# Rows of 640 keys in pieces of 384 and 256 columns, and a step time for each place in the attention's order

## The diff under test

Two parts. The first moves the scores of a row of 640 keys by 128 columns within their two PSUM banks, so that its pieces are 384 and 256 columns wide where they were 512 and 128; the other rows are cut as before. The second replaces one delay for each kind of work by one for each place: of a job in its head, of a pair of jobs, of a chunk, of an output tile in its group. In several groups the new delays are measured from another step than the old ones.

```diff
-AFTER_SCORES = dict(minimum=0.8, exponential=1.24, split_high=2.06, split_low=2.28)
-TURN_PROBS = 2.44
-VALUES = 8.04
-AFTER_VALUES = dict(invert_sums=1.21, outputs_norm=1.63, outputs_add=0.63)
-TURN_STEPS = (6.26, 6.09)
-AFTER_TURN = dict(outputs_high=0.27, outputs_low=0.95)
-Q_STEPS = (0.84, 2.95)
-AFTER_QUERIES = dict(queries_raw=0.13, queries_swap=0.31, queries_turn=0.13)
-O_STEPS = (3.4, 6.23)
-AFTER_OUTPUT = dict(output_add=1.26, output_store=1.5)
-FOLD_STEP = 1.03
-AFTER_FOLD = dict(fold_high=0.17, fold_low=1.03, fold_store=1.5)
+TILE_STEPS = dict(
+    minimum=(-0.42, 0.23, -0.49, -0.82, -0.61, 0.21, 0.36, -0.25),
+    exponential=(1.61, 0.97, 2.03, 1.52, 0.64, 0.37, 0.38, 0.66),
+    split_high=(2.23, 2.11, 2.24, 1.55, 1.33, 0.95, 1.8, 1.91),
+    split_low=(1.76, 0.79, 1.91, 2.55, 2.14, 1.75, 1.71, 1.18),
+)
+PAIR_STEPS = dict(
+    invert_sums=(8.23, 6.95, 9.18, 8.45),
+    turn_probs=(5.23, 4.33, 2.66, 2.07),
+    values=(8.8, 7.92, 8.73, 8.35),
+    outputs_norm=(9.66, 10.06, 9.24, 9.25),
+)
+CHUNK_STEPS = dict(outputs_add=(14.98, 13.21))
+ROW_STEPS = dict(
+    outputs_turn=(14.61, 14.2),
+    outputs_high=(14.56, 14.28),
+    outputs_low=(14.46, 15.23),
+)
+QUERY_STEPS = dict(
+    queries=(0.39, 2.76),
+    queries_raw=(0.5, 3.53),
+    queries_swap=(-0.19, 5.42),
+    queries_turn=(6.59, 7.15),
+)
+OUTPUT_STEPS = dict(
+    output=(12.97, 15.02, 20.12, 22.27, 28.99, 31.31, 37.63, 38.22),
+    output_add=(13.13, 15.43, 21.15, 23.0, 28.63, 30.85, 37.39, 38.77),
+)
...
+def first_col(j):
+    return P if (j + 1) * P % CW == P and j else 0
+
 def halves(j):
-    width = (j + 1) * P
-    return [(c, min(CW, width - c)) for c in range(0, width, CW)]
+    first, width = first_col(j), (j + 1) * P
+    ends = sorted({0, width} | {c - first for c in range(CW, first + width, CW)})
+    return [(c, end - c) for c, end in zip(ends, ends[1:])]
...
     def scores_of(self, i):
-        return self.s_ps[i % NS][:, 0:(JOBS[i][1] + 1) * P]
+        j = JOBS[i][1]
+        return self.s_ps[i % NS][:, first_col(j):first_col(j) + (j + 1) * P]
...
     for i in range(NJ):
         at(i, "scores", i)
-        then(i, AFTER_SCORES, i)
+        then(i, TILE_STEPS, i % JT, i)
     for u in range(NJ // 2):
-        at(2 * u + 1 + TURN_PROBS, "turn_probs", u)
-        step = 2 * u + 1 + VALUES
-        at(step, "values", u)
...
+        then(2 * u + 1, PAIR_STEPS, u % 4, u)
+    for k in range(NJ // 4):
+        then(4 * k + 3, CHUNK_STEPS, k % 2, k)
+        if k // 2 % 2:
+            then(4 * k + 3, ROW_STEPS, k % 2, k // 4, k % 2)
...
     def scores(i):
-        s = M.s_ps[i % NS]
+        s = M.scores_of(i)
```

More of the change, by code:

```diff
@@ L40 @@
 CW = 512
-AFTER_SCORES = dict(minimum=0.8, exponential=1.24, split_high=2.06, split_low=2.28)
-TURN_PROBS = 2.44
-VALUES = 8.04
-AFTER_VALUES = dict(invert_sums=1.21, outputs_norm=1.63, outputs_add=0.63)
-TURN_STEPS = (6.26, 6.09)
-AFTER_TURN = dict(outputs_high=0.27, outputs_low=0.95)
-Q_STEPS = (0.84, 2.95)
-AFTER_QUERIES = dict(queries_raw=0.13, queries_swap=0.31, queries_turn=0.13)
-O_STEPS = (3.4, 6.23)
-AFTER_OUTPUT = dict(output_add=1.26, output_store=1.5)
-FOLD_STEP = 1.03
-AFTER_FOLD = dict(fold_high=0.17, fold_low=1.03, fold_store=1.5)
+TILE_STEPS = dict(
[10 more added lines that the diff above has]
+)
+CHUNK_STEPS = dict(
+    outputs_add=(14.98, 13.21),
+)
[13 more added lines that the diff above has]
+    output_add=(13.13, 15.43, 21.15, 23.0, 28.63, 30.85, 37.39, 38.77),
+)
+FOLD_STEPS = dict(
+    fold_values=(1.56, 0.95),
+    fold_high=(0.94, 0.98),
+    fold_low=(1.46, 0.41),
+)
+QUERIES_LOAD, OUTPUT_LOAD, FOLD_STORE = 6.54, 41.67, 5.15
+VALUES_LOAD = (3.0, 1.74)
+OUTPUT_STORE = (17.4, 24.37, 25.94, 26.01, 36.32, 37.12, 39.08, 49.46, 1.5)
+LAST_OUTPUT = dict(output=(0.0,), output_add=(1.26,))
 END_STEP, END_EVERY = 16.49, 3.75
@@ L460, in at, with then @@
         turns.append((step, len(turns), turn))
-    def then(step, delays, *which):
-        for what, delay in delays.items():
-            at(step + delay, what, *which)
+    def then(step, delays, place, *which):
+        for what, places in delays.items():
+            at(step + places[place], what, *which)
     for i in range(NJ):
         at(i, "scores", i)
-        then(i, AFTER_SCORES, i)
+        then(i, TILE_STEPS, i % JT, i)
     for u in range(NJ // 2):
-        at(2 * u + 1 + TURN_PROBS, "turn_probs", u)
-        step = 2 * u + 1 + VALUES
-        at(step, "values", u)
[L473 to L482, removed]
+        then(2 * u + 1, PAIR_STEPS, u % 4, u)
[3 more added lines that the diff above has]
+            then(4 * k + 3, ROW_STEPS, k % 2, k // 4, k % 2)
     for n in range(1, NHEADS):
         for c in range(2):
-            step = JT * (n - 1) + Q_STEPS[c]
-            at(step, "queries", n, c)
-            then(step, AFTER_QUERIES, n, c)
+            then(JT * (n - 1), QUERY_STEPS, c, n, c)
         if n + 1 < NHEADS:
-            at(step + 1, "queries_load", n + 1)
+            at(JT * (n - 1) + QUERIES_LOAD, "queries_load", n + 1)
     for g in range(N_GROUPS):
@@ L492, in attention_order @@
             if g < N_GROUPS - 1:
-                step = GROUP_JOBS * (g + 1) + JT * (m // 2 + 1) + O_STEPS[m % 2]
+                step = GROUP_JOBS * (g + 1)
+                then(step, OUTPUT_STEPS, m, g, j)
             else:
                 step = NJ + END_STEP + END_EVERY * m
-            at(step, "output", g, j)
-            at(step + AFTER_OUTPUT["output_add"], "output_add", g, j)
+                then(step, LAST_OUTPUT, 0, g, j)
             if g % NG == NG - 1:
-                at(step + AFTER_OUTPUT["output_store"], "output_store", g, j)
-            if m == JT - 1 and NG <= g + 2 < N_GROUPS:
-                at(step + 1, "output_load", g + 2)
+                at(step + OUTPUT_STORE[m if g < N_GROUPS - 1 else -1], "output_store", g, j)
+        if NG <= g + 2 < N_GROUPS:
+            at(GROUP_JOBS * (g + 1) + OUTPUT_LOAD, "output_load", g + 2)
     for p in range(NH // 2):
[L503 to L506, removed]
+        step = JT * (p // GK * GH + GH - GK + p % GK)
+        then(step, FOLD_STEPS, p % GK, p)
         if p % GK == GK - 1:
-            at(step + AFTER_FOLD["fold_store"], "fold_store", p // GK)
+            at(step + FOLD_STORE, "fold_store", p // GK)
         if p + 1 < NH // 2:
-            at(step + 1, "values_load", p + 1)
+            at(step + VALUES_LOAD[p % GK], "values_load", p + 1)
     step, over = NJ + EARLY_START, max(turns)[0]
```

## The program it belongs to

```python
q = (rms_norm(x @ wq_a.T) * q_norm_w) @ wq_b.T        # 32 heads of 128 + 64
scores = (q_nope @ k_nope.T + rope(q_pe) @ rope(k_pe).T) / sqrt(192)
scores = where(causal, scores, min)                   # 1024 x 1024 per head, per batch
out = softmax(scores) @ v                             # 32 heads of 128
attn = concat(out) @ wo.T
x = x + layernorm(attn)                               # attn is of layernorm(x)
x = x + layernorm(ffn(layernorm(x)))                  # 512 -> 1376 -> 512, silu(gate) * up
```

## Where the time went without the edit

| | us |
|---|---|
| median of 3 runs | 1650.92 (1649.01 to 1651.37) |
| the profiled execution, its own time | 1654.97 |
| its span in the profile | 1653.2 |
| TensorE busy | 1552.6 (94%) |
| VectorE busy | 1113.6 (67%) |
| ScalarE busy | 1109.4 (67%) |
| GpSimd busy | 954.6 (58%) |
| TensorE's share of the chain that ended last | 68% |

### Its profile

The page is one execution under the profiler, slowest core; times in us unless marked ns, Lnnn a source line. Parts: engine busy times, 40 slices in busy tenths (PEclk is TensorE's granted clock), DMA queues, the critical chain, the costliest instruction groups (busy, mean ns, idle before and its releaser), DMA issues.

```text
span 1653.2 us, 30456 instructions
## 1 busy us (share of the span) xinstructions
PE 1552.6 (94%) x10720; PEld 1291.8 (78%) x10720; DVE 1113.6 (67%) x2509; ACT 1109.4 (67%) x2203; POOL 954.6 (58%) x913
## 2 busy tenths in 40 slices
PE   6878999999999999999999999999987999999997
PEld 5766788788887788787888888888865778888875
DVE  6767777778887777876788778887775342323344
ACT  5677888787887787877888878887765553212134
POOL 2656767677776777677776778777723221111124
PEclk9899999999999999999999999999999999999999
DMA  8659999999999999999999999998997200101022
GB/s 285 232 146 204 186 205 189 198 182 197 214 176 200 186 202 198 192 197 193 177 195 184 177 191 188 184 192 172 186 203 269 83 27 18 59 1 40 1 77 102
DMA packets 661096, 268.85 MB, mean 163 GB/s; under 512 B 608432, under 2 KB 619184, under 8 KB 658768
## 3 DMA queue, kind: packets, MB, share of 16 engines
q1 hardware_dynamic: 660944, 266.90, 75.3%
HBM read 69.70 MB, written 29.36 MB: 60 GB/s over the span
## 4 chain that ended last, share of the span: by engine, by line
PE 68%; DVE 8%; POOL 8%; ACT 7%; DMA 5%; issue 3%; SPq 2%; POOLq 0%; ACTq 0%; DVEq 0%
PE s_ps L1021 17%; PE x_ps L121 15%; PE f_ps L121 13%; PE o_ps L1035 12%; PE fd_ps L121 6%; DMA qs<-q_raw 2%; POOL qf L1625 2%; POOL q_low L1632 2%; POOL qs L1622 2%; SPq L822 2%; PE x_ps L1044 1%; DMA pt<-pk 1%; DMA weff_in<-weff 1%; ACT pk L1238 1%; ACT ot_high L1256 1%
## 5 line engine op out<-in xcount | busy, mean ns | idle before, releaser
L1466 DVE SCALAR_TENSOR_TENSOR pk<-s_ps,pk 128x512 f16<-128x512 f32 (+7 forms) x512 | 386.1, 754 | 116.1 <-ACT pk L1238 114.2
L1230 ACT ACTIVATE s_ps<-s_ps,nbias 128x512 f32<-128x512 f32 (+7 forms) x512 | 366.2, 715 | 94.1 <-DVE nbias L1453 85.2
L1453 DVE CUSTOM_DVE_ANT_0 s_ps<-s_ps,far_sb 128x512 f32<-128x512 f32 (+7 forms) x512 | 387.9, 758 | 47.9 <-PE s_ps L1021 47.7
L1238 ACT ACTIVATE pk<-s_ps 128x512 f16<-128x512 f32 (+7 forms) x512 | 336.1, 657 | 18.8 <-DMA pt<-pk 12.9
L1035 PE MATMUL o_ps<-lat,pt 128*128 128x130 f16 x4608 | 311.3, 221 | 9.2 <-ACT o_norm L1247 9.1
L1035 PEld LDWEIGHTS o_ps<-lat,pt 128*128 128x128 f16 x4608 | 267.2, 98 | 42.9 <-issue 35.7
L1021 PE MATMUL s_ps<-k_high,q_high 128*128 128x512 f32 (+3 forms) x768 | 278.9, 363 | 15.7 <-POOL q_low L1632 10.7
L1622 POOL TENSOR_TENSOR qs<-qs,sin_q 64x512 f32<-64x512 f32 x128 | 164.6, 1286 | 204.3 <-DMA qs<-q_raw 197.1
L1021 PE MATMUL s_ps<-k_low,q_high 128*128 128x512 f32 (+3 forms) x768 | 258.1, 348 | 0.0
L1663 POOL TENSOR_TENSOR mid_low<-mid,mid_high 128x512 fp32r<-128x512 f32 (+1 forms) x44 | 56.9, 1293 | 300.3 <-ACT mid_high L1327 300.3
L1021 PE MATMUL s_ps<-k_high,q_low 128*128 128x512 f32 (+3 forms) x768 | 225.8, 348 | 0.0
(11 more groups left out here) (142 smaller groups left out, 2608.0 us busy)
## 6 DMA issues: line engine op xcount, KB each, us to landing
weff_in<-weff SPq DMA_DIRECT2D x64, 256.0 KB, 3.2
qs<-q_raw SPq DMA_DIRECT2D x256, 64.0 KB, 2.2
weff<-weff_sb SPq DMA_DIRECT2D x8, 1024.0 KB, 5.3
wo_sb<-wo SPq DMA_DIRECT2D x16, 512.0 KB, 4.6
m_fold<-m_in SPq DMA_DIRECT2D x8, 1024.0 KB, 6.7
m_in<-m_fold SPq DMA_DIRECT2D x8, 1024.0 KB, 6.3
xin<-x SPq DMA_DIRECT2D x16, 256.0 KB, 4.8
wqn_sb<-wqn SPq DMA_DIRECT2D x8, 512.0 KB, 6.9
```

The lines of the kernel that those rows point to most:

```text
L1230: e.activation(M.scores_of(i), M.scores_of(i), ACT.Exp, bias=M.nbias[:, i % 4:i % 4 + 1], scale=-1.0).then_inc(S.exp)
L1238: e.activation(M.halves_of(i)[:, :, 0, :], M.tiles_of(i), ACT.Copy, scale=P_SCALE).then_inc(S.p_high)
L1453: e.tensor_tensor_reduce(out=s, in0=s, in1=M.far_sb[:, SEQ - width:SEQ], scale=1.0, scalar=3e38, op0=ALU.add, op1=ALU.min, accum_out=M.nbi ...
L1466: e.scalar_tensor_tensor(out=M.halves_of(i)[:, :, 1, :], in0=M.tiles_of(i), scalar=P_SCALE, in1=M.halves_of(i)[:, :, 0, :], op0=ALU.mult, ...
```

## Timing with the edit

Run time went down by 0.85%.

| | before | after |
|---|---|---|
| median of 6 runs, us | 1651.11 (1646.82 to 1657.48) | 1638.53 (1634.33 to 1643.53) |
| ratio to before | | 0.9915 (0.9895 to 0.9936) |
| the profiled execution, its own time, us | 1654.97 | 1637.05 |
| its span, us | 1653.2 | 1635.2 |
| TensorE's share of the chain that ended last | 68% | 73% |

A forecast was written before the change was run, and what follows sets the result against it. The prediction took TensorE's own instructions to bound the attention: 1650.9 us less 5.8 for cheaper matmuls and 2 for fewer stalls gave 1643 us. Range: 1630 to 1655 us, eight times in ten.

The forecast's parts named there:

- The recut row: Attention scores, row of 640 keys: cut into 384 and 256 columns, 0.88 us instead of 0.97; 5.8 us over 64 heads.
- All on the path: Attention: the whole 5.8 us saved by the 640-key rows of 64 heads shortens the kernel.
- The step behind it: Attention, about 165 to 1200 us: TensorE is busy 292.43 of 300 us, so the stage ends when its own instructions do.
- The stalls: Attention: TensorE waits 9.5 us in ten waits for GpSimd's split of the queries; fewer stalls would shorten the stage.
- I count 2 us gained there.: Attention: 2 us gained from TensorE's stalls, beside the 5.8 us of cheaper matmuls.
- what moves is the second pair's value matmuls: Attention order: second pair's value matmuls move one score row earlier, output projections up to two later; also VectorE and ScalarE work.
- are not what TensorE waits for: Attention: the minimum, exponential and splits move on VectorE and ScalarE, but TensorE does not wait for them; no separate size.
- the query chain keeps its order on GpSimd, ScalarE and the DMA queue: Attention: by the step times, the query work keeps its order on these engines and the queue; no separate size.
- The path to a slower kernel: Attention: busy DMA engines delay query swaps, stalling eight or so more heads; 1659 us, chance 0.18 slower by over 0.2%.
- Its price: Attention, delayed query swaps: stalls of some 2 us and their slow clock at eight or so more heads, about 14 us lost.

## Review

### Why the time came out near the forecast, and the cause did not

The forecast was 1643 us, a gain of 7.8, and 1638.53 was measured, a gain of 12.6. The time came close by luck: the sum had one term too large and one too small, and the two errors in part cancelled. The cause of the gain is the new order, and most of it is in one step: the value matmuls stand behind the transposes of the outputs instead of ahead of them, where they cover the time in which ScalarE and VectorE read the transposed outputs out of the shared PSUM bank. 56 waits for that reading, which cost TensorE 21 us from start to start of its matmuls, are gone; longer waits of the transposes for the bank's user before them take a part of it back. With that step alone made in the kernel before, the kernel took 1645.46 us against 1654.96, ratio 0.9938 (0.9916 to 0.996); with the whole new order and no new pieces, ratio 0.9927 (0.9905 to 0.9948); with both parts, 0.9915 (0.9895 to 0.9936).

- "The recut row saves about 0.09 us, and 64 heads have one each: 5.8 us, all on the path." The saving of a row was right: 0.89 us instead of 0.97 where the row waits for nothing. "All on the path" failed for the old order. With the pieces of 384 and 256 columns alone the kernel took 1651.98 us against 1653.28, ratio 0.9995 (0.9979 to 1.001), at most 3.5 us. The step behind it was that a stage in which TensorE is busy for 292 of 300 us ends when TensorE's own instructions do. That share misled: short hold-ups disappear in the recorded, overlapping matmuls, and of the 20.9 us by which the change shortened the stretch from the first to the last score matmul, 20.1 stood in TensorE's busy time. TensorE is held up many times there by GpSimd's queries, by the load of the query weights and by a PSUM bank. The 640 row even stands at such a point: it is the first that needs the second half of the rotated queries. With the cut alone the profiles show 4.2 us more of such waits of the weight loads against 4.8 us saved, but also more time at the lower clock behind the attention. Where the saving went stays open.
- The stalls: "I count 2 us gained there." This term was mis-sized; with the new order alone it was some 12 us. The prediction looked for stalls among the waits for GpSimd's split of the queries. These fell from 9.5 us to 5.1 in the profiles (from 200 to 1190 us), but they are not the main cause: with the value matmuls moved and nothing else they stayed at 9.6 us, and the kernel gained 10.3 us. It passed over 28.8 us in 56 waits of the weight loads for the low half of the transposed outputs, of half a microsecond each. They don't stand high in the waits of TensorE's matmuls (5.2 us), since the modelled ends of matmuls cover most of such a gap; from start to start each costs 0.38 us on average, 21.2 us in 56.
- "what moves is the second pair's value matmuls (one score row earlier), the output projections (up to two rows later)". True of these, and incomplete. The prediction compared the places only with the score rows. The values of the first and third pair also changed places with the transposes (62 times), and this is the step that pays.
- The minimum, exponential and splits on VectorE and ScalarE "are not what TensorE waits for". Right in the kernel before and in the new one, but not a sign that these orders don't matter. TensorE's new order with the other engines in the old one gave 1654.62 us, ratio 1.0005, with 22.1 us of waits of the bank's next user for VectorE's and ScalarE's additions and folds where the kernel before had 3.7 and the changed one 4.7; these rows show only a part of the reason. TensorE's old order with the others in the new one gave 1713.14 us, ratio 1.0361.
- "the query chain keeps its order on GpSimd, ScalarE and the DMA queue". Right for its own steps: GpSimd's program is the same instruction by instruction, on the DMA queue only stores and loads of the output changed places with the swaps (19 times), and the wait for the swapping DMA stayed (175.9 us before, 165.1 after, from 200 to 1190 us). The path to a slower kernel that the prediction named, the DMA engines delaying these swaps, didn't come: their busy share rose from 0.96 to 0.99 in the stage from 900 to 1200 us, and the longest such wait fell from 6.8 to 5.3 us. Its price was also low by its own terms: eight more stalls of some 2 us are 16 us before any slow clock, where it said about 14.

Not settled: whether the cut is worth anything on top of the new order (0.9915 with it against 0.9927 without, overlapping intervals), why TensorE's new order brings nothing without the other engines' when its one step alone brings 10 us, and what the other changed places are worth; the second pair's values, the output projections and the folds were not moved alone.

### What to carry to other kernels

A bank that several kinds of work share is a queue: look at what stands between the instruction that fills it and the next that fills it again, compare that with the time of those that drain it (here 1.3 us of ScalarE and VectorE against a score row of 1.3), and move independent work there. Read the waits of the weight loads beside those of the matmuls, and count short, frequent ones; measure them from start to start, because the busy time can contain them. A shorter instruction on a busy engine need not pay: 5.8 us of shorter rows brought at most 3.5 us here. Orders of engines that hand work to each other are tuned together: TensorE's new order without the others' was worth nothing, and the others' without TensorE's cost 3.6%.

### What the runs showed of the hardware

A score matmul of 128 columns is hardly cheaper than one of 256. A row of 128 keys, then one of 256 (three matmuls each), in TensorE's timeline of the kernel before:

```profile
1079.80 0.22 PE L1021 MATMUL s_ps<-k_high,q_high 128*128 128x128 f32 x1
1079.85 0.28 PE L1021 MATMUL s_ps<-k_low,q_high 128*128 128x128 f32 x1
1079.97 0.27 PE L1021 MATMUL s_ps<-k_high,q_low 128*128 128x128 f32 x1
...
1087.47 0.28 PE L1021 MATMUL s_ps<-k_high,q_high 128*128 128x256 f32 x1
1087.59 0.28 PE L1021 MATMUL s_ps<-k_low,q_high 128*128 128x256 f32 x1
1087.71 0.28 PE L1021 MATMUL s_ps<-k_high,q_low 128*128 128x256 f32 x1
```

Behind another matmul of 128 columns one starts 0.12 us later, and so does one of 256 columns behind its like; only the first step of the short row is shorter (0.05 us). The cut into 384 and 256 columns avoids this: 0.89 us a row for 0.97. Each of these matmuls has a weight load of 128 columns of its own. That this load sets the 0.12 us is likely, but no run here varies it. The Trainium skill (TensorE: Matmul & The Clock Gate, LDWEIGHTS (loading the stationary operand)) gives a weight load by its columns as P / 1.2 ns, by which a load of 128 columns is an estimated 107 ns. The 0.12 us between starts agree with that, the first step of 0.05 us is below it, and the profile's records of these loads are longer, 0.19 us, and overlap.

TensorE's granted clock fell to its lower level behind a stall. In the kernel before it sat idle for 1.94 us until 702.77 us, waiting for GpSimd's split of the queries; from 703.5 to 706.9 us the granted clock was 0.50 (1.2 GHz), though the engine was busy all that time, and eighteen value matmuls took 1.98 us instead of 1.05.
